# A vision tower of four blocks: expert outputs gated feature-major, masks added in TensorE, some VectorE work on GpSimd

**Profile.** The page is one execution under the profiler, slowest core; times in us unless marked ns, Lnnn a source line. Parts: engine busy times, 40 slices in busy tenths (PEclk is TensorE's granted clock), DMA queues, the critical chain, the costliest instruction groups (busy, mean ns, idle before and its releaser), DMA issues.

```text
span 293.3 us, 4038 instructions
## 1 busy us (share of the span) xinstructions
PE 270.5 (92%) x1519; PEld 152.8 (52%) x1519; DVE 134.6 (46%) x402; ACT 113.8 (39%) x215; POOL 21.0 (7%) x44
## 2 busy tenths in 40 slices
PE   5998899989999999968979999999999999699995
PEld 2663575447757884645454444454465544443322
DVE  6226546586327353744681111113180766555442
ACT  4265563446569424155531111111046010537500
POOL 8004000000000000000000000000030000002300
PEclk9999995999999988999999999999999999999999
DMA  7933069999200000000000000000000000000000
GB/s 146 182 93 86 13 139 197 156 164 152 39 0 0 3 2 0 0 0 2 0 0 0 0 0 2 0 0 0 2 1 1 0 2 0 0 2 0 0 1 18
DMA packets 31903, 10.30 MB, mean 35 GB/s; under 512 B 30443, under 2 KB 31566, under 8 KB 31886
## 3 DMA queue, kind: packets, MB, share of 16 engines
q1 hardware_dynamic: 31534, 9.59, 21.6%
q10 hardware_dynamic: 352, 0.48, 0.7%
HBM read 9.93 MB, written 0.13 MB: 34 GB/s over the span
## 4 chain that ended last, share of the span: by engine, by line
PE 69%; DVE 18%; ACT 5%; DMA 3%; issue 2%; SPq 1%; DVEq 0%; ACTq 0%
PE bank L1566 19%; PE bank L1196 5%; PE bank L1429 5%; DMA region_a<-in_x_dram 3%; PE bank L1675 3%; PE bank L1677 3%; PE bank L1439 3%; PE bank L1557 2%; DVE comp L861 2%; DVE region_c L891 2%; PE bank L1345 1%; SPq L286 1%; PE bank L1509 1%; PE bank L1315 1%; PE bank L1374 1%
## 5 line engine op out<-in xcount | busy, mean ns | idle before, releaser
L1196 PE MATMUL bank<-other_b,ident_b 128*128 128x512 bf16 x256 | 66.9, 409 | 4.5 <-POOL other_b L400 3.3
L452 ACT ACTIVATE region_b<-bank 128x512 f32<-128x512 f32 (+3 forms) x50 | 27.7, 570 | 72.3 <-PE bank L1557 48.5
L1566 PE MATMUL bank<-w2s,region_b 128*128 128x512 f32 (+1 forms) x120 | 54.0, 592 | 0.0
L1196 PEld LDWEIGHTS bank<-other_b,ident_b 128*128 128x128 bf16 x256 | 25.7, 106 | 35.9 <-issue 9.8
L1566 PEld LDWEIGHTS bank<-w2s,region_b 128*128 128x128 f32 x120 | 21.6, 190 | 21.5 <-issue 21.5
L1057 DVE TENSOR_TENSOR region_b<-x,upath 128x512 f32<-128x512 f32 x17 | 11.7, 691 | 38.7 <-PE bank L1557 38.3
L464 ACT ACT_TABLE_LOAD x21 | 26.9, 1283 | 1.8 <-PEq L1740 1.4
L452 ACT ACTIVATE region_a<-bank 128x512 f32<-128x512 f32 (+2 forms) x22 | 12.3, 599 | 10.8 <-DVE region_a L1028 2.9
L419 POOL TENSOR_TENSOR xc<-mv,h 128x256 f32<-128x256 f32 x8 | 4.9, 615 | 138.4 <-DVE var L731 134.8
L1557 PEld LDWEIGHTS bank<-ident,region_b 128*128 128x128 f32 x68 | 8.3, 141 | 9.5 <-issue 7.4
L861 DVE TENSOR_REDUCE comp<-bank 128x32 f32<-128x512 f32 x16 | 10.1, 683 | 5.4 <-PE bank L1490 3.0
(11 more groups left out here) (316 smaller groups left out, 379.4 us busy)
## 6 DMA issues: line engine op xcount, KB each, us to landing
w2s<-in_L_ffn_w2s_dram SPq DMA_DIRECT2D x2, 2032.0 KB, 23.6
region_a<-in_x_dram SPq DMA_DIRECT2D x4, 448.0 KB, 8.8
f_w<-in_L_ffn_W_dram SPq DMA_DIRECT2D x4, 256.0 KB, 6.1
w_nat<-in_L_ffn_w_dram SPq DMA_DIRECT2D x2, 256.0 KB
region_c<-in_L_tok_weight_dram ACTq DMA_DIRECT2D x1, 400.0 KB, 4.7
w2e_nat<-in_L_ffn_w_dram SPq DMA_DIRECT2D x1, 340.0 KB
padded<-in_L_attn_Wv_dram SPq DMA_DIRECT2D x2, 128.0 KB
w_end<-in_L_ffn_w_dram SPq DMA_DIRECT2D x2, 84.0 KB
```

Of the source, the lines that this page charges most:

```text
L452: return act.activation(dst, src, func, **kw).then_inc(sem(done), 1)
L1196: pe.matmul(bank[b][:, :], ident_b[:, :], bc(other_b[:, :], 1, 4), start=True, stop=True)
L1566: last = pe.matmul(bank[4 + q][:, :], z_t[:, s, tok(q)], weights, start=first, stop=final, skip_group_check=True)
```

**Old kernel.**

| | before |
|---|---|
| median of 3 runs (lowest to highest) | 296.15 us (294.21 to 296.21) |
| profiled execution, its own time | 294.81 us |
| its span in the trace | 293.3 us, 4038 instructions |
| TensorE (PE) busy | 270.5 us, 92% |
| VectorE (DVE) busy | 134.6 us, 46% |
| ScalarE (ACT) busy | 113.8 us, 39% |
| GpSimd (POOL) busy | 21.0 us, 7% |
| mean granted TensorE clock | 0.981 of full speed |
| chain that ended last | PE 69%, DVE 18%, ACT 5%, DMA 3%, issue 2% |

**Computes.**

```python
h = h + _L0_attn_ref(_layernorm(h), q_weight)      # sigmoid attention inside each image
h = h + _L0_ffn_ref(...)                           # top-k tokens only, gelu
h = h + _L1_attn_ref(...)                          # 8 heads of 64, strictly causal, softmax
h = h + _L1_ffn_ref(...)                           # 8 experts, two per token
h = h + _L2_attn_ref(...)                          # 4 heads of 16, relative positions
h = h + _L2_ffn_ref(...)                           # tree of 255 nodes
h = h + _L3_attn_ref(...)                          # cosine similarity over all 512 tokens
h = h + _L3_ffn_ref(...)                           # 4 heads, rope, causal; 8 experts of 170, two per token

def _L0_attn_ref(input, q_weight):
    query = einsum('bnd,de->bne', input, q_weight)
    att = sigmoid(einsum('bnd,bmd->bnm', query, input))
    return einsum('bnm,bmd->bnd', att, input)

def _L1_ffn_ref(x, Wr, br, ln_g, ln_b, W1, b1, W2, b2):
    probs = softmax(xt @ Wr + br)
    top_p, top_idx = top_k(probs, 2)
    weights = top_p / top_p.sum(axis=-1, keepdims=True)
    xe = layernorm(xt) * ln_g[e] + ln_b[e]
    h = gelu(xe @ W1[e] + b1[e])                   # 64 -> 256, for each expert e
    y = h @ W2[e] + b2[e]                          # 256 -> 64
    return sum over the token's two experts of weights * y

def _L2_attn_ref(...):
    qk_score = einsum('bhtd,bhsd->bhts', q + u_bias, k)
    pos_score = einsum('bhtd,tshd->bhts', q + v_bias, pos)   # pos depends on s - t
    attn = softmax((qk_score + pos_score) / sqrt(hd))
```

**Modification.**

- Block 1's experts: a pair is projected down feature-major, its two experts on the two halves of the partitions of one bank, in four products of 512 columns. The gates are split into three bf16 parts, turned by TensorE, and multiplied by a 0/1 matrix (`pair_rows`) into one row of gates for each feature; VectorE adds the bias and multiplies by the gates in one instruction (`gated1`). GpSimd adds pairs 0 and 1, VectorE pairs 2 and 3, and two accumulating products with `two_i` turn the sums to tokens and add the halves. The two switches of ScalarE's table come after the second pair, no longer after the first, and ranking is done on the logits ahead of the exponential.
- Block 0's attention: the mask is added to the scores by a TensorE product; VectorE no longer multiplies by it.
- `wide` has four buffers, not two. GpSimd spreads every fourth head (two of 8, one of 4, one of 4).
- Relative positions: ScalarE and GpSimd do the first two of three shifts by bits, VectorE adds the last with two instructions to the scores.
- In both attentions with four heads the mask products come earlier, other banks are used, and in block 2 the projection of the values comes behind the scores. The numbers of filler products change.

The diff, cut to its core:

```diff
+            def spread(n, name, probs):
+                pool.wait_ge(*nth(probs))
+                if n >= 4:
+                    pool.wait_ge(sem(f"{name}_tr"), n - 3)
+                pool.tensor_tensor(wide[:, n % 4, :].rearrange("p (k g j) -> p k g j", k=4, g=GRP),
+                                   bc(comp[:, 4 * n:4 * n + 4, :], 2, GRP),
+                                   bc(bc(same[:, :], 2, SEQ), 1, 4), ALU.mult).then_inc(sem(f"{name}_wide_{n}"), 1)
+            for n in range(1, 3):
                 centre(hs[n], f"x{n + 1}")
+            spread(3, "a1", "a1_probs")
+            spread(7, "a1", "a1_probs_2")
+            centre(hs[3], "x4")
+            pool.wait_ge(sem("f1_gated"), 2)
+            pool.tensor_tensor(features1[:, 0, :], features1[:, 0, :], features1[:, 1, :], ALU.add)\
+                .then_inc(sem("f1_first_sum"), 1)
+            centre(hs[4], "x5")
+            pool.wait_ge(sem("p2_parts"), 2)
+            link(pool.tensor_tensor(moved[:, 1, :, :], moved[:, 1, :, :], moved[:, 0, :, :], ALU.add))
+            link(pool.tensor_scalar(moved[:, 0, :, 0:9], moved[:, 1, :, 2:11], bits[:, 1, 1:2], None, ALU.mult))
+            link(pool.tensor_scalar(moved[:, 2, :, 0:9], moved[:, 1, :, 0:9], bits[:, 0, 1:2], None, ALU.mult))
+            pool.tensor_tensor(moved[:, 2, :, 0:9], moved[:, 2, :, 0:9], moved[:, 0, :, 0:9], ALU.add)\
+                .then_inc(sem("posadd_ready"), 1)
+            spread(3, "a2", "a2_probs")
...
-                            act.wait_ge(sem("f1_down"), 2 * i - 3 + half)
+                            act.wait_ge(sem("f1_down"), i - 1)
...
             gelu1(0)
+            gelu1(1)
             table_for(ACT.Exp)
             evac(small[:, 0, 0:Q * NE].rearrange("p (q e) -> p q e", q=Q),
                  small[:, 1, 0:Q * NE].rearrange("p (q e) -> p q e", q=Q), "r1_shifted", 1, "r1_exp", ACT.Exp)
             table_for(ACT.Gelu)
+            for i in range(2, NE // 2):
+                gelu1(i)
             for i in range(1, NE // 2):
-                gelu1(i)
-            evac(gates_t[:, :], bank[3][0:NE, :], "g1_tr", 1, "g1t_ready")
+                evac(gate_row[:, i, :], bank[GATE_BANKS[i]][:, :], "f1_gate_mm", i + 1, "f1_rows_by_act")
...
+            by_place = bank[0][:, 0:Q * HEADS4 * 2 * SEQ].rearrange("p (b r) -> p b r", r=2 * SEQ)
+            for n, step in enumerate((4, 0)):
+                evac(moved[:, n, :, :], by_place[:, :, step:step + 11], "p2_mm", 1, "p2_parts", ACT.Identity,
+                     scale=bits[:, 1 - n, 0:1])
+            evac(v4[:, :, :], tiles(5, P), "qk2_mm", 4, "v2_ready")
...
-            dve.wait_ge(sem("sig_ready"), 1)
-            dve.tensor_tensor(att0[:, :, :], att0[:, :, :], bc(same_tok[:, :], 1, Q), ALU.mult)\
-                .then_inc(sem("att0_ready"), 1)
...
                 if extra is not None:
-                    link(dve.tensor_tensor(c, c, extra, ALU.add))
+                    for n in range(2):
+                        link(dve.scalar_tensor_tensor(out=c, in0=extra[:, :, n:n + SEQ], scalar=bits[:, n, 2:3], in1=c,
+                                                      op0=ALU.mult, op1=ALU.add))
...
-                if n >= 2:
-                    dve.wait_ge(sem(f"{name}_tr"), n - 1)
-                dve.tensor_tensor(wide[:, n % 2, :].rearrange("p (k g j) -> p k g j", k=4, g=GRP),
+                if n >= 4:
+                    dve.wait_ge(sem(f"{name}_tr"), n - 3)
+                dve.tensor_tensor(wide[:, n % 4, :].rearrange("p (k g j) -> p k g j", k=4, g=GRP),
...
             shift(slice(16, 32), "a1", strict_bias[:, :])
-            for n in range(2, 4):
-                spread(n, "a1")
-            normalize(slice(16, 32), "a1", 2, zero_first=True)
-            for n in range(4, 8):
+            spread(2, "a1")
+            normalize(slice(16, 32), "a1", 2, "a1_probs_2", zero_first=True)
+            for n in range(4, 7):
...
+            def split_gates(name, which):
+                dve.wait_ge(*nth(f"{name}_gates"))
+                g = gates[:, which, :, :]
+                link(dve.tensor_copy(gate_parts[:, :, 0, :], g))
+                link(dve.tensor_tensor(gate_parts[:, :, 1, :], g, gate_parts[:, :, 0, :], ALU.subtract))
+                link(dve.tensor_tensor(gate_rest[:, :, :], g, gate_parts[:, :, 0, :], ALU.subtract))
+                dve.tensor_tensor(gate_parts[:, :, 2, :], gate_rest[:, :, :], gate_parts[:, :, 1, :], ALU.subtract)\
+                    .then_inc(sem(f"{name}_parts"), 1)
+                dve.wait_ge(sem(f"{name}_parts_tr"), 1)
+                dve.tensor_copy(parts_t[:, :], bank[3][0:3 * NE, :]).then_inc(sem(f"{name}_parts_t"), 1)
+            split_gates("r1", 0)
+            def gated1(i):
+                dve.wait_ge(sem("f1_down"), i + 1)
+                if i:
+                    dve.wait_ge(sem("f1_rows_by_act"), i)
+                else:
+                    dve.wait_ge(*nth("f1_row_by_dve"))
+                dve.scalar_tensor_tensor(out=features1[:, i, :], in0=bank[i % 3][:, :],
+                                         scalar=cols128[:, COL_B2 + i:COL_B2 + i + 1], in1=gate_row[:, i, :],
+                                         op0=ALU.add, op1=ALU.mult).then_inc(sem("f1_gated"), 1)
+            dve.wait_ge(sem("f1_gate_mm"), 1)
+            dve.tensor_copy(gate_row[:, 0, :], bank[GATE_BANKS[0]][:, :]).then_inc(sem("f1_row_by_dve"), 1)
+            for i in range(NE // 2):
+                gated1(i)
+            dve.wait_ge(sem("f1_gated"), NE // 2)
+            dve.tensor_tensor(features1[:, 2, :], features1[:, 2, :], features1[:, 3, :], ALU.add)\
+               .then_inc(sem("f1_pairs_summed"), 1)
+            dve.wait_ge(sem("f1_tokens"), 1)
+            link(dve.tensor_tensor(hs[4][:, :, :], hs[3][:, :, :], tiles(4), ALU.add))
...
-            dve.wait_ge(sem("p2_mm"), 1)
-            near = bank[0][:, 0:Q * HEADS4 * 2 * SEQ].rearrange("p (b r) -> p b r", r=2 * SEQ)
-            for n, (step, to) in enumerate(((4, moved[:, 1, :, :]), (2, moved[:, 2, :, 0:9]), (1, posadd[:, :, :]))):
-                width = SEQ - 1 + step
-                far = moved[:, 0, :, 0:width]
-                link(dve.tensor_scalar(far, near[:, :, step:step + width], bits[:, 1, n:n + 1], None, ALU.mult))
-                link(dve.scalar_tensor_tensor(out=to, in0=near[:, :, 0:width], scalar=bits[:, 0, n:n + 1], in1=far,
-                                              op0=ALU.mult, op1=ALU.add))
-                near = to
...
             def attention4(name, bias, extra):
                 for q in range(Q):
-                    compact(q, 1 + q, f"{name}_s")
+                    compact(q, SCORE_BANKS[name][q], f"{name}_s")
                 dve.wait_ge(sem(f"{name}_s_comp"), 4)
+                if extra is not None:
+                    dve.wait_ge(*nth("posadd_ready"))
                 shift(slice(0, 16), name, bias, extra)
-                normalize(slice(0, 16), name, 1)
-                for q in range(Q):
-                    spread(q, name)
-            attention4("a2", None, posadd[:, :, :])
+                normalize(slice(0, 16), name, 1, f"{name}_probs")
+                for h in range(HEADS4 - 1):
+                    spread(h, name)
+            attention4("a2", None, moved[:, 2, :, 0:9])
...
-            stay_busy(0, 2)
+            stay_busy(0, 1)
+            pe.matmul(bank[4][:, :], ident_b[:, :], bc(other_b[:, :], 1, 4), start=True, stop=False)
             pe.wait_ge(sem("qt0_ready"), 1)
             for q in range(Q):
-                last = pe.matmul(bank[4][:, tok(q)], xt[0][0:D, tok(q)], qt0[:, tok(q)], start=True, stop=True)
+                last = pe.matmul(bank[4][:, tok(q)], xt[0][0:D, tok(q)], qt0[:, tok(q)], start=False, stop=(q == Q - 1))
             last.then_inc(sem("s0_mm"), 1)
-            stay_busy(0, 5)
-            pe.wait_ge(sem("att0_ready"), 1)
+            stay_busy(0, 3)
+            pe.wait_ge(sem("sig_ready"), 1)
...
-            def down1(e):
-                i, s = e // 2, e % 2
-                pe.wait_ge(sem("f1_ht"), 4 * i + 3 + s)
-                if e >= 2:
-                    pe.wait_ge(sem("f1_gated"), e - 1)
+            def down1(i):
+                pe.wait_ge(sem("f1_ht"), 4 * i + 4)
+                if i >= 3:
+                    pe.wait_ge(sem("f1_gated"), i - 2)
+                for c in range(2):
+                    for s in range(2):
+                        last = pe.matmul(bank[i % 3][s * D:(s + 1) * D, :], f1_w2[:, 2 * i + s, c, :],
+                                         hidden1[i % 2][:, s, c, :], start=(c == 0), stop=(c == 1))
+                last.then_inc(sem("f1_down"), 1)
+            def turn_gates(name):
+                pe.wait_ge(*nth(f"{name}_parts"))
                 for q in range(Q):
-                    for c in range(2):
-                        last = pe.matmul(tiles(1 + s)[:, q, :], hidden1[i % 2][:, s, c, tok(q)], f1_w2[:, e, c, :],
-                                         start=(c == 0), stop=(c == 1))
```

(170 more changed lines are left out.)

8 lines of the change are left out of this document (removed).

**Estimate beforehand.** TensorE was taken to bound block 1's expert stage, then ScalarE. Terms of 6 + 0.7 + 1.1 + 1.0 + 2.1 = 10.9 us gave 285.2 us, taken as 286.0 for slower GpSimd, between 282.5 and 290.5.

**Outcome.** Change in run time: -3.1%.

The median is 286.41 us (285.26 to 291.07, four runs) against 295.19 us for the kernel before beside it: ratio 0.969, 95% interval 0.962 to 0.976. The forecast was 286.0 us, between 282.5 and 290.5.

A forecast was written before the change was run, and what follows sets the result against it.

The forecast's parts named there:

- The expert stage: Block 1's experts: new projection down replaces TensorE's narrow products and the bias product; the stage gains about 6 us.
- four wide products on two halves of the partitions: Block 1's projection down: four 512-column products take 2.0 us a pair, not 3.71; 6.8 us less over four pairs.
- ScalarE becomes the limit: Block 1's experts: the limit moves from TensorE to ScalarE, whose 16 activations take 9.6 us, with two table switches.
- the price of the new steps: Block 1's experts: gate rows, copies, last gated multiply, pair sum and turn to tokens cost an estimated 2 us.
- One spread moved to GpSimd in each attention: Three attentions: each loses one VectorE spread of 0.70 us, 2.1 us in all.
- the step that frees VectorE: Three attentions: one spread of 0.70 us in each comes off VectorE's part of the chain.
- The relative attention's front: Value projection (0.95 us) behind the scores, mask products ahead; second scaled addition costs some 0.4 us: net 1.1 us gained.
- The last attention's masks: Last attention: the four mask products, 1.02 us, move into a wait; 1.0 us gained.
- block 0's mask: Block 0's attention: VectorE's mask product, 0.70 us, becomes a TensorE product ahead of the wait; 0.7 us gained.
- strongest way to a slower kernel: Late gates, GpSimd's late spreads and position sums, sinking TensorE clock: about 300 us; slower by over 1% given 0.03.

**Why the total was right, and which of its terms were not.**

The kernel fell from 295.19 to 286.41 us (ratio 0.969, 0.962 to 0.976). **The main cause is the new expert stage of block 1.** Put alone into the kernel before it gave 289.7 us where that took 294.5 us on the same chip, 4.8 us less; with the old stage put back into the changed kernel, the stage went from 20.6 to 25.3 us in the trace. The total came out as forecast (286.0 us), but in part by luck: of the 10.9 us that the terms added up to, the stages show 6.8 us at full clock, and some 2 us that no term had came from the granted clock.

**The expert stage, forecast as about 6 us: 4.8 us between the two profiles, 4.65 us with only this stage put back.** That four wide products on two halves of the partitions take half the time of 16 narrow ones was read off the last stage of the same trace (1.01 us for two) and held: 1.87 us for 3.71, and 14.7 us for all four pairs became 7.5 us, 7.2 us less where 6.8 us were forecast. The step that ScalarE becomes the limit failed. From 82 to 96 us TensorE is busy for 14.00 of 14.00 us, ScalarE for 12.36, and ScalarE's last activation ends at 96.25 us, 0.5 us before TensorE ends the third pair's products down (96.78 us). What was mis-sized is the price of the new steps, an estimated 2 us behind the last expert. First, they do not all stand behind it: the products that turn the gates and make their rows hold TensorE for 1.4 us ahead of the last product down, where the old turn of the gates took 0.4 us. So the last product down ended 17.5 us after the first product of the stage and no longer 23.7 us: 6.2 us. Second, behind it stood 2.7 us (99.40 to 102.12) in the place of the 1.3 us before, of which 1.2 us were the bias product. Of the 2.7 us, 2.0 us are the turn to tokens, 16 instructions that the sum had in one lump with four other steps. The new steps cost 1.0 + 2.7 = 3.7 us and not 2: 7.2 + 1.3 - 3.7 = 4.8 us.

**One spread moved to GpSimd in each attention, forecast as 3 x 0.7 us: 0.2 us in all, wrong in the step that frees VectorE.** The timeline of the changed kernel in the relative attention:

```profile
118.29 2.77 DVE L935 TENSOR_TENSOR wide<-comp,same 128x512 f32<-128x512 f32 x3
118.34 1.57 POOL L443 TENSOR_TENSOR wide<-comp,same 128x512 f32<-128x512 f32 x1 [2.93 <-DVE comp L928]
```

and of the same kernel with all spreads on VectorE:

```profile
120.39 2.50 DVE L931 TENSOR_TENSOR wide<-comp,same 128x512 f32<-128x512 f32 x4
```

Three spreads beside GpSimd's one take 2.77 us; four without it take 2.50 us. The chain shows where the time goes: the first spread is 0.7 us, the first two together are 2.18 us, so the second, which begins while GpSimd works, takes 1.5 us, and TensorE waits for it. The trace fits what the Trainium skill says ("SBUF — State Buffer", section "🔬 SBUF: two separate sides"): VectorE with two inputs in SBUF and GpSimd reading SBUF share a port pair, which one of them holds for its whole instruction while the other blocks. Both spreads have two inputs in SBUF. GpSimd's ends 0.93 us after VectorE's first, whether it began 0.05 us behind it (and took 1.57 us) or 0.19 us behind it (1.43 us, in block 1's attention), and VectorE's second ends 0.56 us after GpSimd's.

At full clock, from the start of the spreads to the next statistics or sum, the relative attention took 8.90 us before, 8.43 us changed and 7.67 us with GpSimd left out, and the last attention 8.02, 7.56 and 6.80 us. Block 1's attention, from its first projection to the next statistics, took 27.76 us before, 28.53 us changed and 27.40 us with GpSimd left out. So this part became 0.8 us slower by the change, and over the three GpSimd's share cost about 2.6 us, while the change as a whole gained 0.2 us of the forecast 2.1 us. With the spreads taken back the kernel measured 284.07 us, 2.75 us less than the changed one beside it (286.82 us). What helped in these stages is what was left, the four buffers and the earlier turn of the fourth head that they allow: TensorE turns all four heads in one run of 2.46 us, without a wait between them. No run has the four buffers alone in the kernel before; that the 2.8 us between 8.90 + 8.02 + 27.76 and 7.67 + 6.80 + 27.40 us are theirs is read from the traces and not shown by a run.

**The relative attention's front, forecast as 1.1 us: 0.1 us at full clock.** The value projection did go behind the scores. But one mask product was put ahead of the transposes, and it waits until ScalarE has laid out the position encodings; the sum had no term for this wait:

```profile
106.27 0.39 PE L1364 MATMUL bank<-other_b,ident_b 128*128 128x512 bf16 x1 [1.41 <-ACT pos_bd L637]
```

So the transposes come 3.9 us after the statistics (102.57 to 106.49) and not 2.8 us, as in the kernel before with the new expert stage alone (104.98 to 107.75). From the statistics to the first compaction the changed kernel takes 10.53 us and that one 11.04 us: 0.5 us gained, of which the second scaled addition takes 0.43 us back. The profile of before misled here: its clock was low in this stretch (0.78 from 109 to 115 us), its fillers ran late and the transposes behind them too, at 3.7 us, so a wait of this length could not be seen in it.

**The last attention's masks, 1.0 us, and block 0's mask, 0.7 us: right.** From the statistics to the first compaction the last attention takes 12.19 us and not 13.17; block 0's part 6.6 and not 7.3 us. The latter alone can't be seen in the median (295.18 us against 294.48, ratio 0.996 to 1.003).

The prediction's strongest way to a slower kernel, of about 300 us, had the gates late by some 6 us and GpSimd's position sums late by 2 us. It did not come about: the first row of gates was made at 94.59 us, before the third pair went down, and VectorE could add the positions 0.03 us behind the last compaction (115.57 to 115.60).

**What the sum didn't have: the clock.** In the profiled execution of before, nine fillers in block 0 took 3.86 us, and the granted clock from 42 to 49 us was 0.60. In the changed kernel's profile it was 1.00 from 37 to 53 us, and from the statistics of block 0's second norm to the transposes of the third the trace is 2.0 us shorter (13.8 us for 15.8), with no edit to the work in it. That is chance in part: the changed kernel had a mean clock of 0.981 in other runs, and spans of 286.3 and 286.8 us there, against 283.4 at 1.0. At 0.980 to 0.982 the kernel before had 292.9 to 293.6 us, so at like clock the change is worth 6.1 to 7.3 us of span, which is what the stages add up to (4.8 + 0.2 + 0.1 + 1.0 + 0.7 = 6.8 us), and the other 2 to 3 us of the 9.3 are clock. Yet the kernel before never came above 0.987 in 27 runs, and the changed one did in five of eight; the kernel before with the new expert stage alone did in one of four (0.999). Whether the new order makes the low stretches rarer, or how, stays open; moving block 0's mask alone didn't.

The Trainium skill, "TensorE: Matmul & The Clock Gate", has a section "HAM oscillation — how this bites in real kernels" on a clock that falls in the midst of a kernel. The traces agree that it does; what brings it on here no run has shown.

**What to carry to other kernels.**

Before giving GpSimd a share of VectorE's elementwise work, ask whether the two will run at the same time with their inputs in SBUF; here the help cost 2.6 us by the traces and 2.75 us of 287 by the medians, and what gained was the extra buffers. Before a limit is said to move to another engine, count the new work that the old one gets. Take the price of a new product shape from a place in the same trace that has it already, but size the steps behind the last product one by one, as each stands in the chain in full. And before a wait is called free, check the granted clock of the stretch that seems to hide it.

**What the runs showed of the hardware.**

- A GpSimd multiply of 128x512 f32 with two inputs in SBUF beside VectorE's took 1.54 us on the mean; GpSimd's sum of the same size, with no VectorE spread beside it, 1.28 us, and its multiplications of the same size in the last block 1.05 us. VectorE's spreads went from 0.69 to 0.98 us on the mean.
- One kernel's spans differ by 3 to 4 us with where and how long the granted clock is low: 291.0 us at 0.988 and 295.0 us at 0.969 for the same instructions. A gain of 0.7 us drowns in that; the trace by stages still shows it.
- Four products 128x64 by 128x512 f32, two to each half of the output partitions, took 1.87 us; 16 narrow products with 64 columns each (32 instructions), of the same arithmetic, 3.71 us, both at full clock.
